# Dealing out the value projections of an attention kernel, two chains per score step

## The diff under test

A new list holds the value chains that are still to be emitted. Where the batch stood, its 8 chains are now put on that list; ahead of the scores of each step, two of them are taken off and emitted. So in pair 0 each of the steps J = 0 to 3 of units 1, 2 and 3 is preceded by the two halves of one value tile. The number of instructions of each kind is unchanged. `emit_vproj_one(tt, half)` is the body of the old double loop, and the projection of tiles 0 to 3 ahead of attention stays as it was.

```diff
-    def emit_vproj(tiles):
-        for tt in tiles:
-            for half in range(2):
+    def emit_vproj_one(tt, half):
...
+    def emit_vproj(tiles):
+        for tt in tiles:
+            for half in range(2):
+                emit_vproj_one(tt, half)
...
+    pending_v = []
 
     def do_scores(idx):
         p, ic, J = steps[idx]
         if (p, ic) != cur_unit[0]:
             if p == 0 and ic > 0:
-                emit_vproj(range(4 * ic, 4 * ic + 4))
+                pending_v.extend((tt, hf) for tt in range(4 * ic, 4 * ic + 4)
+                                 for hf in range(2))
             cur_unit[0] = (p, ic)
+        for _ in range(2):
+            if pending_v:
+                emit_vproj_one(*pending_v.pop(0))
         emitters[(p, ic)][0](J, idx % 4)
```

More of the change, by code:

```diff
@@ L342, in tr_flush @@
                        pbase=pbase)
-    def emit_vproj(tiles):
-        for tt in tiles:
-            for half in range(2):
+    def emit_vproj_one(tt, half):
+        if True:
+            if True:
                 slot = halfbanks[(tt * 2 + half) % 4]
```

## The computation

```
x = x + attn(layernorm(x))      # rope on q and k, causal softmax, @ Wo + bo
x = x + ffn(layernorm(x))       # token shift, sigmoid(xr Wr) * (relu(xk Wk)^2 Wv)

attn: q = rope(h @ Wq), k = rope(h @ Wk), v = h @ Wv
      out = softmax(causal(q k^T / 8)) v
```

## Where the time went without the edit

| what | value |
| --- | --- |
| time, median of 2 runs | 971.72 us (969.36 to 974.08) |
| time of the profiled execution / its span | 970.45 us / 968.9 us |
| spans of the 8 cores | 958.8 to 968.9 us |
| busy PE / DVE / ACT, whole span | 754.7 / 579.4 / 436.8 us |
| the three batches: first matmul, first score behind it | 229.9 and 245.2; 253.8 and 267.8; 280.9 and 294.8 us |
| first 16 matmuls of the first batch / of each later 16 there | 5.05 us / 3.62 us |
| idle ACT over the three batches | 15.95, 14.31, 14.31 us |
| mean granted PE clock, 227 to 247 / 247 to 270 / 270 to 296 us | 0.91 / 1.00 / 1.00 |

### Profiler output for the unedited kernel

The page is one execution under the profiler, slowest core; times in us unless marked ns, Lnnn a source line. Parts: engine busy times, 40 slices in busy tenths (PEclk is TensorE's granted clock), DMA queues, the critical chain, the costliest instruction groups (busy, mean ns, idle before and its releaser), DMA issues.

```text
span 968.9 us, 12953 instructions; the slowest of 8 cores (958.8 to 968.9 us)
## 1 busy us (share of the span) xinstructions
PE 754.7 (78%) x4288; PEld 299.4 (31%) x4288; DVE 579.4 (60%) x740; ACT 436.8 (45%) x580; POOL 42.9 (4%) x83
## 2 busy tenths in 40 slices
PE   0216999969998787878787877858998599297998
PEld 0113444423332222222222222212443244043443
DVE  3454453562554948484857575755787886056587
ACT  3444331311246676767686767652444233022200
POOL 3100010000000000001300000000001000101000
PEclk9999999989999999999998999896999699598999
DMA  7960337320000000001860000010000500500533
GB/s 181 197 168 22 82 71 132 86 65 1 3 4 3 7 6 9 4 9 19 176 212 9 4 9 4 9 47 3 1 1 14 75 1 1 87 1 8 123 152 153
DMA packets 21121, 52.30 MB, mean 54 GB/s; under 512 B 3360, under 2 KB 5408, under 8 KB 21056
## 3 DMA queue, kind: packets, MB, share of 16 engines
q0 software_dynamic: 10816, 24.20, 13.5%
q1 hardware_dynamic: 8704, 23.07, 7.8%
q10 hardware_dynamic: 1536, 4.20, 1.9%
HBM read 47.26 MB, written 8.39 MB: 57 GB/s over the span
## 4 chain that ended last, share of the span: by engine, by line
PE 53%; DVE 15%; ACT 13%; DMA 11%; issue 5%; POOL 1%; DVEq 0%; ACTq 0%; SPq 0%; POOLq 0%
ACT er L491 11%; PE psO L505 10%; DVE denl L523 5%; DMA xri<-x 5%; PE psO L402 5%; PE psA L474 5%; PE psA L352 3%; PE psO L766 3%; PE psB L598 3%; PE psB L352 2%; DMA swp<-qraw 2%; PE psA L402 2%; PE psA L598 2%; PE psB L402 2%; DVE xr L669 2%
## 5 line engine op out<-in xcount | busy, mean ns | idle before, releaser
L523 DVE RECIPROCAL denl<-psO 64x1024 f32<-64x1024 f32 x32 | 209.9, 6561 | 118.5 <-PE psO L513 117.5
L505 PE MATMUL psO<-er,vsb 128*64 128x512 bf16 (+3 forms) x640 | 180.6, 362 | 74.3 <-ACT er L491 48.3
L491 ACT ACTIVATE er<-psA 128x1024 bf16<-128x1024 f32 (+1 forms) x160 | 150.2, 939 | 130.2 <-PE psA L479 93.6
L513 PE MATMUL psO<-er,ones 128*64 128x512 bf16 (+3 forms) x640 | 186.4, 372 | 0.0
L491 ACT ACTIVATE er<-psB 128x1024 bf16<-128x1024 f32 (+2 forms) x160 | 136.0, 850 | 12.6 <-PE psB L488 7.3
L505 PEld LDWEIGHTS psO<-er,vsb 128*64 128x64 bf16 x640 | 47.5, 108 | 143.8 <-issue 137.1
L320 PE MATMUL psO<-idb,hs 128*128 128x128 bf16 x128 | 16.2, 306 | 71.2 <-ACT hs L305 68.8
L474 PE MATMUL psA<-qt,kt 64*128 64x512 bf16 (+1 forms) x160 | 60.8, 380 | 0.0
L479 PE MATMUL psA<-qt,kt 64*128 64x512 bf16 (+1 forms) x160 | 60.7, 380 | 0.0
L418 DVE TENSOR_TENSOR swp<-swp,sinb 128x2048 bf16<-128x2048 bf16 x16 | 19.6, 1226 | 67.6 <-DMA swp<-qraw 58.4
L479 PE MATMUL psB<-qt,kt 64*128 64x512 bf16 (+2 forms) x160 | 56.4, 353 | 0.3
(11 more groups left out here) (129 smaller groups left out, 1191.4 us busy)
## 6 DMA issues: line engine op xcount, KB each, us to landing
xri<-x SPq DMA_DIRECT2D x16, 512.0 KB, 5.5
ax<-x POOLq DMA_DIRECT2D x16, 512.0 KB, 12.8
out<-ax SPq DMA_DIRECT2D x16, 512.0 KB, 2.6
swp<-qraw ACTq DMA_DIRECT2D x24, 128.0 KB, 2.4
swp<-qraw SPq DMA_DIRECT2D x24, 128.0 KB, 2.6
wa<-wq POOLq DMA_DIRECT2D x8, 256.0 KB, 13.2
wb<-wk POOLq DMA_DIRECT2D x8, 256.0 KB, 12.6
wa<-wv POOLq DMA_DIRECT2D x8, 256.0 KB, 11.3
```

Of the source, the lines that this page charges most:

```text
L491: A("act", (lambda sreg=sreg, es=es, w=w: lambda sc: sc.activation(es[:, :].rearrange("p (a b) -> p a b", a=2)[:, :, 0:w], sreg[:, :].rear ...
L505: lambda t: t.matmul(psO[0:64, ocol + rel:ocol + rel + w], E_v[:, 1024 * J + 64 * h:1024 * J + 64 * h + 64], es[:, ecol:ecol + w], start=( ...
L513: lambda t: t.matmul(psO[64:128, ocol + rel:ocol + rel + w], ones128[:, 0:64], es[:, ecol:ecol + w], start=(J == 0), stop=(J == nJ - 1), t ...
L523: A("dve", (lambda psO=psO: lambda v: v.reciprocal(DENl[64:128, :], psO[64:128, :]))(), reads=[otokA, otokB], writes=["denl"], name=f"rcp{ ...
```

## Expected

Pair 0 was taken as bound by PE, with short waits for ACT. Scores of step 4 at 25.4 us instead of 18.4 lose 7 us, three times: +21, plus 3 for the clock, gives 995 us; range 984 to 1004.

## Timing with the edit

Change in run time: +3.0%.

| kernel | time, median | ratio to before, 95% interval |
| --- | --- | --- |
| before | 969.60 us | |
| after the change | 999.68 us (997.45 to 1001.71) | 1.0304 (1.0285 to 1.0322) |

The account below looks back on a forecast made before the run.

Parts of the forecast that it names:

- The tail stops PE for 4 us per boundary: Step 2 of each batch: DVE's reciprocal and products hold it 8 us, so scores go at 19.0 us instead of 15.0.
- The hand-over of the bank from cast to scores: Tile and scores share a bank: second head's scores wait about 1.0 us for the cast, four times instead of once per batch.
- ACT's idle time is no reserve: Pair 0: PE is busy while ACT idles; hiding ACT's waits behind projections gives back only some tenths of a us per step.
- The clock costs 1 to 2 us more at each boundary: After the 5 us pause: if it lowers PE's granted clock, each boundary loses 1 to 2 us more; 3 us taken in all.
- Nothing behind has slack to return the loss: After the boundaries: the 7 us lost three times, +21 us, is not won back later.
- Not slower, if the new pauses fall into waits that PE has anyway: Strongest way to not slower: pauses overlap PE's existing waits, half the loss hidden, 982 us; within 2% given 0.26.
- a term of -0.2: In the sum from a batch's start to the scores of step 4: 0.2 us subtracted, with no reason stated.

## Looking back

### Why the prediction was right

The main cause of the 30.1 us is the reciprocal of the former unit on DVE, 6.56 us long and with its two products 8 us, which after the change stands between the casts of the second and the third value tile. DVE works in order, the scores of step 2 (steps count from 0) need the bank that the third tile's casts empty, and PE, in order too, waits 4.1 to 4.2 us at each of the three places where a batch stood and runs the next tile at a lower clock. With nothing changed but this tail moved behind the casts the kernel took 981.17 us instead of 999.68, a ratio to the kernel before of 1.0075 instead of 1.0304, so that 9.2 of the 30.1 us were left; with the reciprocal left at its place but replaced by a copy of 1.23 us, which leaves the normalisation of three units out, it took 981.60 us. The Trainium skill, "PSUM — Partial Sum Buffer", Engine vs sequencer instructions, states that VectorE's queue is strictly first in, first out; the trace agrees, since the casts began at 280.56 us, behind the last product, though PE had filled the bank at 277.2.

- *The tail stops PE for 4 us per boundary (the place where a batch stood).* Right in mechanism and size. On the slowest core step 2 took 9.5 to 9.7 us with the tail ahead of the casts, and 5.4 us with it behind them: 4.1 to 4.3 us, 12.6 in all. The forecast had these scores start 19.0 us behind the boundary's first value matmul; at the second boundary the second head's started there, at 282.25 - 263.28 us.
- *The hand-over of the bank from cast to scores costs 1.0 us in each of four steps, some 3 us net per boundary.* Right. With the tail out of the way a boundary took 22.1 us against 19.2 before: 2.9 us, three times, 8.8 us in all. In each step the second head's scores started about 1.01 us behind the first head's, 0.62 of it idle PE and 0.39 in which the first head's matmul ran alone; where nothing had to wait before, the two ran side by side, 0.01 us apart. Once per batch they had been 0.45 us apart before, and some 0.6 us of waits for ACT went, so 4 x 1.01 - 0.45 - 0.6 = 3.0 us.
- *ACT's idle time is no reserve, and hiding the exponentials gives back only tenths of a us per step.* Right. From the first boundary on PE's waits for ACT in pair 0 fell from 4.6 to 2.8 us, 0.15 us for each of the twelve steps.
- *The clock costs 1 to 2 us more at each boundary, 3 us taken in all.* This is the term that was mis-sized. The step behind the pause took 7.1 to 7.9 us, and 5.4 us where the pause was taken away: 2.1, 1.6 and 2.4 us, 6.2 in all. The mean granted clock in that step of the second boundary was 0.77, and 1.00 without the pause.
- *Nothing behind has slack to return the loss.* Right. Pairs 1 to 7 even took 1.8 us more, but one core of the kernel before took as long there; the cause is open.
- *Not slower, if the new pauses fall into waits that PE has anyway.* They did not, because PE had hardly any: 4.6 us in the whole stretch.

The account: 12.6 us for the pause, 6.2 for the clock behind it and 8.8 for the hand-overs are 27.6 us, against 27.7 measured in pair 0 (the first two terms are of the slowest core, the measured one is the median of the cores). With 1.8 us in the later pairs 0.6 us is left, less than the spread of the runs. The forecast's sum, 25.5 us per boundary by its own terms though it says 25.4, came with the clock's 3 us to 24 us of loss, 6 short of the 30.1 measured; a term of -0.2 in it has no row behind it. That the time of 999.68 us came within 5 us of the 995 forecast is in part luck, since the kernel before took 969.60 us here and not the 971.72 that the forecast started from.

### What to carry to other kernels

Before work is dealt out in smaller pieces, ask in which order the engine that empties the buffers will now meet its instructions: a long one that nobody waits for, here a reciprocal of 6.56 us, does no harm behind a batch and stops everything when it comes between two evictions. An idle engine is no reserve while another one is full: ACT sat idle for 14 us per batch, but PE was busy all that time, so the split had little to win. And where a producer and the next user of a bank stand in the same step, count the eviction's last part as a wait once per step, not once per batch, and count with it what no longer runs side by side: 0.62 us of idleness cost 1.01 us here.

### What the runs showed of the hardware

A pause of 4.2 us cost PE half as much again behind it: 12.6 us of pauses were followed by 6.2 us lost to the lower clock, and with only the pauses of 0.62 us, one per step, the granted clock at the second place where a batch had stood was 1.00. Two heads' score matmuls of 64 rows each, 0.39 us long, started 0.01 us apart and so ran together; kept apart by a wait for the second one's bank, they took their times one after the other. On the same 64x1024 tile from PSUM the reciprocal took 6.56 us on DVE and a copy 1.23 us.
